# Narrow attention in 64x64 and 32-column array tiles, with probabilities normalised ahead of their transposes

## The chip, the cores and the metric

The kernel runs on the 8 cores of one Trainium2 chip as one program; each core works on its own eighth of the batch and nothing is exchanged. The metric is the device time in microseconds of the slowest core. The profile shows one execution on that core, with TensorE (PE, and PEld for its weight loads), VectorE (DVE), ScalarE (ACT), GpSimd (POOL) and SyncE (SP), which issues the loads.

## The reference

The input is x and a context, both 64 sequences x 64 tokens x 256 features in float32, and a byte mask over the context. Four layers follow: L0 and L1 are cross attentions with 16 heads of 16 features (the narrow ones), L1 with an MLP behind it, L2 is an attention over channels, L3 has two cross attentions with 16 heads of 128 features (the wide ones) and an MLP. The narrow attention is

```python
Q = (hidden_states @ Wq.T).reshape(B, Tt, HEADS, HEAD_DIM).transpose(0, 2, 1, 3)
scores = jnp.einsum('bhtd,bhsd->bhts', Q, K) * scale
attn = jax.nn.softmax(scores, axis=-1)          # 16 heads of 16, 64 x 64 scores each
out = jnp.einsum('bhts,bhsd->bhtd', attn, V)
out = out.transpose(0, 2, 1, 3).reshape(B, Tt, D) @ Wo.T
```

and the result of L0 is x + tanh(gate) * out, of L1 out + residual, then layer norm, MLP and residual again.

## The kernel before

A core has 8 sequences, called units, of 64 tokens; two units are one tile of 128 tokens, four tiles in all, and a half is two tiles (four units). Products that need precision take a high and a low fp32r part of each operand (three products a term, in feature_major and token_major, all recorded at L479). Every engine has its program written out by hand. The narrow stage of both layers is one pipeline of 22 slots (narrow() of each engine): L0's units start in slots 0 to 7, L1's in slots 11 to 18.

For one unit: narrow_score (L595) multiplies a zero-padded query block q_block (two head-quarters of 64 queries side by side, 128 rows) with a masked key block k_block into one of two PSUM banks: 2 matmuls of 128x128 weights and 256 columns. On float32 operands a matmul is recorded as two passes. narrow_find_max on DVE scales and adds the mask bias (L1391) and takes the maximum (L1395); narrow_shift on POOL subtracts it (L1736); narrow_exponent on ACT (L1070); two slots after the scores narrow_turn on TensorE transposes the 128x512 probabilities in four pieces (L605), ACT copies them out (narrow_read_turned, L1076), and one slot later narrow_attend (L625) multiplies them as 128x64 weights with a block of 34 columns of v_block: 32 for two heads and 2 columns of ones, which give the sums of the probabilities. The result is token-major, 64 partitions for each unit. DVE then takes the reciprocal of the sums and multiplies (narrow_head_normal, L1403 and L1405, once for each tile) into x_norm; TensorE transposes a half of it back (narrow_turn_heads, recorded at L463), ACT and DVE make its high and low part (narrow_heads_high L1084, narrow_heads_low L1414), and narrow_project multiplies with the output weights in slot start + 8.

Scores of unit n wait for the bias pass of unit n - 2 (two banks). probs has four buffers, probsT two. Between these steps TensorE has the projections for values, keys and queries of both layers, the transposes of the layer norms (turn_normal), and one filler (a quarter of a kv block of the wide layers, key_or_value, 1.4 us) in slots 6, 8 to 13, 16 and 18 to 21. POOL makes the low parts of the kv blocks in slots 1, 8 and 13 (kv_low_part L1715, then the shift L1721 and the learned key L1729), the deviation of each layer norm (L1694), and the row additions (L1704). ACT makes chain_hi and kv_hi, DVE chain_lo (L1286) of each weight block. The front banks are handed over in the order of the list FRONT.

## Time and profile before

| | us |
|---|---|
| three runs, median (lowest to highest) | 431.91 (431.47 to 432.11) |
| the profiled execution | 431.01 |
| its span on the slowest core | 429.0 |
| spans of all cores | 424.9 to 429.0 |
| TensorE busy in the span | 404.4 |
| DVE, ACT, POOL busy | 252.3, 245.2, 130.0 |

The page gives the busy time of each engine and then the span in 40 slices, each digit a tenth; the narrow stage lies in about slices 3 to 11. The granted clock of TensorE (PEclk) is in tenths of full speed. Busy time of TensorE contains the drain of pipelined matmuls, so the spacing of starts says what a matmul costs, not its duration.

### The profile page before, as it was taken

Reading aid. Unit: us, or ns where it says so; the run is one execution under the profiler, and the core shown is the slowest. Engines: PE = TensorE matmul, PEld = TensorE weight load, DVE = VectorE, ACT = ScalarE, POOL = GpSimd, SP = SyncE. Lnnn points to the kernel's source line nnn. Section 1 sums busy time; section 2 is a strip of 40 time slices with the busy share of each in tenths; the row PEclk is TensorE's granted clock in tenths of the full one; section 3 lists DMA queues with packets and bytes.
Section 4 is the critical chain, followed back from the end, with each engine's and each line's share of the span. In section 5 each row is a group of like instructions: output and inputs, shape, how many; then the busy total and the mean of one; then the engine's idle time right before and its main releaser. Section 6 shows DMA issues by size and latency. Waiting matters only on the chain.

```text
span 429.0 us, 8257 instructions; the slowest of 8 cores (424.9 to 429.0 us)
## 1 busy us (share of the span) xinstructions
PE 404.4 (94%) x3170; PEld 351.8 (82%) x3170; DVE 252.3 (59%) x501; ACT 245.2 (57%) x458; POOL 130.0 (30%) x136
## 2 busy tenths in 40 slices
PE   6888999998999999899999999999899999999897
PEld 5776888787898766678988878898778888878897
DVE  6668678584757546656444553547364536566743
ACT  2767734835676455537554555355556454667662
POOL 3445232732140302326251451343035410111300
PEclk9689999999999999999999999999999999999999
DMA  6947050230124200503032053125110103011001
GB/s 173 281 125 197 2 147 1 42 108 2 50 63 141 93 2 0 196 2 112 15 122 75 2 174 121 56 97 156 64 51 0 50 2 95 34 70 51 0 2 50
DMA packets 9990, 32.41 MB, mean 76 GB/s; under 512 B 1312, under 2 KB 3168, under 8 KB 9952
## 3 DMA queue, kind: packets, MB, share of 16 engines
q1 hardware_dynamic: 9952, 31.88, 23.7%
q8 instruction: 26, 0.43, 0.4%
q14 instruction: 12, 0.10, 0.1%
HBM read 30.31 MB, written 0.52 MB: 72 GB/s over the span
## 4 chain that ended last, share of the span: by engine, by line
PE 61%; issue 17%; DVE 9%; POOL 5%; DMA 4%; ACT 2%; SPq 1%; POOLq 0%; DVEq 0%; ACTq 0%
PE bank L479 29%; PE bank L724 5%; PE bank L884 5%; PE bank L866 4%; PE bank L625 3%; PE bank L595 3%; DMA early_store<-in_ctxT 3%; PE bank L844 2%; POOL probs_wide L1758 2%; DVE x_norm L1329 2%; PE bank L779 2%; DMA chain_raw<-in_chain 1%; PE bank L463 1%; PE bank L856 1%; PE bank L605 1%
## 5 line engine op out<-in xcount | busy, mean ns | idle before, releaser
L1758 POOL TENSOR_TENSOR probs_wide<-exp_wide,inv_sum 128x256 f32<-128x256 f32 x32 | 21.5, 672 | 122.6 <-DVE inv_sum L1573 122.6
L1286 DVE TENSOR_TENSOR chain_lo<-chain_raw,chain_hi 128x1024 fp32r<-128x1024 f32 x28 | 44.2, 1588 | 12.3 <-ACT chain_hi L982 12.3
L1186 ACT ACTIVATE q_wide<-bank,columns 128x512 f32<-128x512 f32 x32 | 22.0, 686 | 37.6 <-PE bank L479 37.4
L479 PE MATMUL bank<-xT_hi,chain_hi 128*128 128x256 f32 (+1 forms) x148 | 39.0, 346 | 3.2 <-DVE chain_lo L1286 2.3
L479 PE MATMUL bank<-xT_lo,chain_hi 128*128 128x256 f32 (+1 forms) x148 | 37.2, 334 | 0.3 <-DVE xT_lo L1343 0.2
L479 PE MATMUL bank<-xT_hi,chain_lo 128*128 128x256 f32 (+1 forms) x148 | 36.8, 330 | 0.0
L982 ACT ACTIVATE chain_hi<-chain_raw 128x1024 fp32r<-128x1024 f32 x28 | 29.2, 1051 | 12.2 <-DMA chain_raw<-in_chain 8.5
L1561 DVE TENSOR_REDUCE row_max<-bank 128x4 f32<-128x260 f32 x32 | 13.6, 424 | 37.9 <-PE bank L844 37.9
L1715 POOL TENSOR_TENSOR kv_lo<-kv_raw,kv_hi 128x1024 fp32r<-128x1024 f32 x11 | 26.3, 2391 | 22.4 <-ACT kv_hi L988 22.2
L1694 POOL TENSOR_TENSOR rstd<-rstd,minus_half 128x2 f32<-128x2 f32 x14 | 10.2, 729 | 72.2 <-DVE rstd L1322 72.2
L479 PE MATMUL bank<-kv_hi,cT_hi 128*128 128x256 f32 x128 | 28.4, 304 | 3.0 <-DVE late_store L1300 0.9
L1579 DVE SCALAR_TENSOR_TENSOR head_lo<-bank,columns,head_hi 128x512 fp32r<-128x512 f32 x26 | 19.5, 751 | 19.1 <-ACT head_hi L1211 19.1
L884 PE MATMUL bank<-chain_hi,head_hi 128*128 128x256 f32 x104 | 30.0, 288 | 0.0
L884 PE MATMUL bank<-chain_lo,head_hi 128*128 128x256 f32 x104 | 29.1, 280 | 0.0
L884 PE MATMUL bank<-chain_hi,head_lo 128*128 128x256 f32 x104 | 29.1, 280 | 0.0
L1736 POOL TENSOR_TENSOR probs<-probs,row_max 128x512 f32<-128x512 f32 x16 | 17.7, 1106 | 35.5 <-DVE row_max L1395 35.5
L479 PEld LDWEIGHTS bank<-xT_lo,chain_hi 128*128 128x128 f32 x148 | 25.3, 193 | 3.6 <-DVE xT_lo L1343 0.9
L1202 ACT ACTIVATE probsT_wide<-bank 64x256 f32<-64x256 f32 x64 | 23.9, 374 | 7.5 <-PE bank L856 6.7
L479 PEld LDWEIGHTS bank<-xT_hi,chain_lo 128*128 128x128 f32 x148 | 25.4, 193 | 2.7
L479 PEld LDWEIGHTS bank<-xT_hi,chain_hi 128*128 128x128 f32 x148 | 23.4, 194 | 5.0 <-DVE chain_lo L1286 2.5
L1192 ACT ACTIVATE exp_wide<-exp_wide 128x260 f32<-128x260 f32 x32 | 13.4, 418 | 23.2 <-DVE exp_wide L1564 23.1
L479 PE MATMUL bank<-kv_lo,cT_hi 128*128 128x256 f32 x128 | 25.7, 282 | 0.0
(199 smaller groups left out, 1120.7 us busy)
## 6 DMA issues: line engine op xcount, KB each, us to landing
chain_raw<-in_chain SPq DMA_DIRECT2D x28, 512.0 KB, 3.9
kv_raw<-in_kv SPq DMA_DIRECT2D x11, 768.0 KB, 4.5
contexts<-in_kv SPq DMA_DIRECT2D x5, 768.0 KB, 5.0
v_there<-v_here SPq DMA_DIRECT2D x8, 128.0 KB, 3.6
rows<-in_rows SPq DMA_DIRECT2D x1, 640.0 KB, 10.1
contexts<-in_ctx SPq DMA_DIRECT2D x2, 256.0 KB, 3.4
x_norm<-in_xT SPq DMA_DIRECT2D x1, 512.0 KB, 8.1
early_store<-in_ctxT SPq DMA_DIRECT2D x1, 512.0 KB, 13.8
```

Of the source, the lines that this page charges most:

```text
L479: mm = pe.matmul(to, stationary(left, k), moving(right, k), start=(n == 0 and k == 0), stop=(n == len(parts) - 1 and k == depth - 1))
L724: mm = pe.matmul(bank[:, first:first + D], left[:, at % HIDDEN_DEPTH, i * HALF + t * P:i * HALF + (t + 1) * P], right[:, (2 * j + i) % 4, ...
L866: mm = pe.matmul(wide_head_bank(i, h)[:, t * P:(t + 1) * P], value_store(u)[:, t, h % 2 * WHD:(h % 2 + 1) * WHD], probsT_wide[:, h % 2, t, ...
L884: mm = pe.matmul(wide_out_banks[s][:, u * D:(u + 1) * D], left[:, t * P:(t + 1) * P], right[:, h % 4, :], start=(h == 0 and u == 0 and k = ...
L982: nc.scalar.activation(chain_hi[:, b % CHAIN_SLOTS, :], chain_raw[:, b % CHAIN_RAW, :], ACT.Identity).then_inc(chain_high, 1)
L1186: nc.scalar.activation(q_wide[:, h % 2, :], front[0][:, :], ACT.Identity, bias=col(f"bq_w{i}", h)).then_inc(front_read[0], 1)
L1202: nc.scalar.activation(probsT_wide[s, h % 2, :, s], turn_bank[s, 0:HALF].rearrange("p (t n) -> p t n", n=SEQ), ACT.Identity).then_inc(w_tu ...
L1286: nc.vector.tensor_tensor(chain_lo[:, at, :], chain_raw[:, b % CHAIN_RAW, :], chain_hi[:, at, :].bitcast(F32), ALU.subtract).then_inc(chai ...
L1579: nc.vector.scalar_tensor_tensor(out=low, in0=wide_head_bank(i, h)[:, :], scalar=col(f"bias_v_w{i}", h), in1=high.bitcast(F32), op0=ALU.ad ...
L1715: nc.gpsimd.tensor_tensor(kv_lo[:, at, :], raw_of(u)[:, 0:BLOCK], kv_hi[:, at, :].bitcast(F32), ALU.subtract).then_inc(kv_low, 1)
L1736: nc.gpsimd.tensor_tensor(probs[:, at, :, :], probs[:, at, :, :], top, ALU.subtract).then_inc(shifted, 1)
L1758: nc.gpsimd.tensor_tensor(probs_wide[:, h % 2, :, :], exp_wide[:, h % 2, :, 0:SEQ], inv, ALU.mult).then_inc(w_normed, 1)
```

## The change

The queries are no longer padded: qT holds them feature-major, and a tile's scores are 16 matmul passes (8 matmuls) of 64 rows and 64 columns of weights, four array tiles in turn: row halves for the two groups of heads, column halves for the two units. Bank 0 then holds the heads of the lower feature half for both units, bank 1 those of the upper half; the scores of a tile wait for the bias passes of the whole tile before. Each of the 128x512 softmax steps is for one bank; the mask comes as 128 x 256 bytes instead of a row of 512 broadcast. After the exponent DVE sums the probabilities and takes the reciprocal (narrow_invert_sums), POOL multiplies (narrow_normalise), and only then are they transposed. The attend has v_block as the weights (128 x 32 for two heads, no ones) and the transposed probabilities as 64 moving columns, with four column tiles in turn; its result is feature-major, so that head normalisation, the transposes of the heads and their place in FRONT fall away, and ACT and DVE read the head banks. The first projection of a layer comes in slot start + 7.

```diff
-PAIR_COLUMNS = 2 * NHD + 2
+PAIR_COLUMNS = 2 * NHD
...
-            q_block, k_block = local("q_block", KT, UNITS, 2, SEQ), local("k_block", KT, UNITS, QH, SEQ)
+            qT, k_block = local("qT", KT, TOK), local("k_block", KT, UNITS, QH, SEQ)
...
-            probs, probsT = local("probs", NARROW_DEPTH, HEADS // 2, SEQ), local("probsT", 2, 4, P)
+            probs, probsT = local("probs", NARROW_DEPTH, HEADS // 2, SEQ), local("probsT", NARROW_DEPTH, 4, P)
...
-            sp.dma_start(mask_bytes[:, :], a["mask"].broadcast_to([P, TOK])).then_inc(mask_loaded, 16)
+            sp.dma_start(mask_bytes[:, :], a["mask"]).then_inc(mask_loaded, 16)
...
-            def narrow_score(g, b):
+            def narrow_score(g, t):
...
-                wait_count(pe, biased, n - 1)
+                wait_count(pe, biased, 2 * n)
                 for m in range(KT):
-                    mm = pe.matmul(score_banks[n % 2][:, m * HALF:(m + 1) * HALF],
-                                   q_block[:, m, b, :, :].rearrange("p h n -> p (h n)"),
-                                   k_block[:, m, b, :, :].rearrange("p h n -> p (h n)"), start=True, stop=True)
+                    for bank, rows_of in zip(score_banks, HALVES):
+                        for half, part in enumerate(HALVES):
+                            b = 2 * t + half
+                            mm = pe.matmul(bank[part, m * HALF:(m + 1) * HALF], qT[rows_of, m, b * SEQ:(b + 1) * SEQ],
+                                           k_block[rows_of, m, b, :, :].rearrange("p h n -> p (h n)"), start=True, stop=True)
...
             def narrow_turn(g, b):
                 n = UNITS * g + b
-                pe.wait_ge(exped, n + 1)
+                pe.wait_ge(normed, n + 1)
...
-            def narrow_attend(g, b):
+            def narrow_attend(g, t):
...
+                for b in (2 * t, 2 * t + 1):
+                    at = b % 4 * SEQ
+                    for m in range(KT):
+                        for j in range(QH):
+                            block, i = 2 * t + j // 2, m * 2 + j % 2
+                            mm = pe.matmul(head_banks[s][j * PAIR_COLUMNS:(j + 1) * PAIR_COLUMNS, m * HALF + at:m * HALF + at + SEQ],
+                                           v_block[:, b, m * QH + j, :],
+                                           probsT[:, block % NARROW_DEPTH, i, b % 2 * SEQ:(b % 2 + 1) * SEQ], start=True, stop=True)
...
-            def narrow_turn_heads(g, s):
...
-                        if 0 <= slot - start < UNITS:
-                            narrow_score(g, slot - start)
+                        if slot - start in range(0, UNITS, 2):
+                            narrow_score(g, (slot - start) // 2)
...
-                        if 0 <= slot - start - 2 < UNITS:
+                        if slot - start in range(4, UNITS + 4, 2):
+                            narrow_attend(g, (slot - start - 4) // 2)
+                        if slot - start in range(2, UNITS + 2):
                             narrow_turn(g, slot - start - 2)
-                        if slot == start + 8 and g == 0:
-                            narrow_project(g, 0)
...
                         if slot == start + 7:
-                            narrow_turn_heads(g, 0)
-                        elif slot == start + 8 and g == 1:
                             narrow_project(g, 0)
...
                 for m in range(KT):
-                    for half, part in enumerate(HALVES):
-                        last = nc.scalar.activation(q_block[part, m, units, half, :],
-                                                    bank[part, m * HALF:(m + 1) * HALF].rearrange("p (b n) -> p b n", n=SEQ),
-                                                    ACT.Identity, bias=col("bq1", m)[part] if g else 0.0)
+                    last = nc.scalar.activation(qT[:, m, part], bank[:, m * HALF:(m + 1) * HALF], ACT.Identity,
+                                                bias=col("bq1", m) if g else 0.0)
...
             def narrow_heads_high(g, s):
-                act.wait_ge(front_full[s], front_use(s, f"heads{g}") + 1)
+                act.wait_ge(attended, TILES * g + HALF_TILES * (s + 1))
...
                     for g, start in enumerate(NARROW_START):
+                        if 0 <= slot - start - 1 < UNITS:
+                            narrow_exponent(g, slot - start - 1)
+                        if slot == start + 6:
+                            narrow_heads_high(g, 0)
                         if 0 <= slot - start - 2 < UNITS:
                             narrow_read_turned(g, slot - start - 2)
-                        if 0 <= slot - start - 1 < UNITS:
-                            narrow_exponent(g, slot - start - 1)
-                        if slot == start + 7:
-                            narrow_heads_high(g, 0)
...
-            def narrow_head_normal(g, t):
...
+            def narrow_invert_sums(g, b):
+                n, at = UNITS * g + b, b % NARROW_DEPTH
+                dve.wait_ge(exped, n + 1)
+                nc.vector.tensor_reduce(row_sum[:, at, :], probs[:, at, :, :], AX.X, ALU.add).then_inc(summed, 1)
+                dve.wait_ge(summed, n + 1)
+                nc.vector.reciprocal(inv_sum[:, at, :], row_sum[:, at, :]).then_inc(inverted, 1)
...
                     for g, start in enumerate(NARROW_START):
-                        if slot - start in (5, 7, 9):
-                            narrow_head_normal(g, (slot - start - 5) // 2)
                         if 0 <= slot - start < UNITS:
                             narrow_find_max(g, slot - start)
+                        if 0 <= slot - start - 1 < UNITS:
+                            narrow_invert_sums(g, slot - start - 1)
...
+            def narrow_normalise(g, b):
+                n, at = UNITS * g + b, b % NARROW_DEPTH
+                pool.wait_ge(inverted, n + 1)
+                inv = inv_sum[:, at, :].rearrange("p (h a) -> p h a", a=1).broadcast_to([P, HEADS // 2, SEQ])
+                nc.gpsimd.tensor_tensor(probs[:, at, :, :], probs[:, at, :, :], inv, ALU.mult).then_inc(normed, 1)
...
                     for g, start in enumerate(NARROW_START):
+                        if 0 <= slot - start - 2 < UNITS:
+                            narrow_normalise(g, slot - start - 2)
                         if 0 <= slot - start < UNITS:
                             narrow_shift(g, slot - start)
...
-            nc.gpsimd.memset(q_block[:].rearrange("p k b h n -> p (k b h n)"), 0.0).then_inc(zeroed, 1)
```

## Rows read from the trace of the kernel before

**Rows 1.** The page: TensorE's busy time, and its granted clock in 40 slices.
```profile
PE 404.4 (94%) x3170; PEld 351.8 (82%) x3170; DVE 252.3 (59%) x501; ACT 245.2 (57%) x458; POOL 130.0 (30%) x136
PEclk9689999999999999999999999999999999999999
```
**Rows 2.** Windows: us, busy (count) of PE, PEld, DVE, ACT, POOL; clock, DMA, GB/s.
```profile
21.40:109.90 88.50, 80.88 (x656) 70.70 (x657) 62.77 (x116) 53.73 (x103) 35.28 (x32) 0.98 0.26 76
24.20:27.60 3.40, 3.40 (x15) 3.22 (x16) 1.49 (x3) 0.62 (x2) 1.05 (x1) 0.50 0.51 163
69.20:98.50 29.30, 28.17 (x232) 24.49 (x232) 21.85 (x39) 16.67 (x30) 15.27 (x14) 1.00 0.18 55
```
**Rows 3.** Chain that ended last, one unit in it: start, us, what.
```profile
45.64 1.05 PE bank L625 x16
46.69 1.06 PE bank L595 x4
47.75 0.44 PE bank L605 x4
```
**Rows 4.** Groups by form on DVE, 21.4 to 109.9: count, busy, mean ns.
```profile
L1395 DVE TENSOR_REDUCE row_max<-probs 128x8 f32<-128x512 f32 x16 | 11.0, 686 | 0.6
...
L1405 DVE TENSOR_TENSOR x_norm<-bank,inv_heads 128x256 f32<-128x256 f32 x8 | 3.4, 424 | 0.3
...
L1403 DVE RECIPROCAL inv_heads<-bank 128x16 f32<-128x16 f32 x8 | 2.0, 253 | 5.0 <-PE bank L625 4.9
```
**Rows 5.** The same groups on POOL and on ACT, same stretch.
```profile
L1736 POOL TENSOR_TENSOR probs<-probs,row_max 128x512 f32<-128x512 f32 x16 | 17.7, 1106 | 35.5 <-DVE row_max L1395 35.5
...
L1070 ACT ACTIVATE probs<-probs 128x512 f32<-128x512 f32 x16 | 10.0, 627 | 4.3 <-POOL probs L1736 4.2
```
**Rows 6.** The tile inv_sum: its reciprocals in the wide layers, min/median/max ns.
```profile
L1573 DVE RECIPROCAL inv_sum<-row_sum x32: 177/178/179, 188.6 to 388.7; 128x4 f32<-128x4 f32 x32
```
**Rows 7.** TensorE's timeline at a wide score: start, us, what.
```profile
245.30 0.73 PE L844 MATMUL bank<-late_store,q_wide 128*64 128x65 f32 x16
245.96 0.50 PE L479 MATMUL bank<-cT_hi,kv_hi 128*128 128x512 f32 x1
```
**Rows 8.** Timelines of DVE and POOL where they meet, and DVE alone.
```profile
56.01 3.21 DVE L1329 TENSOR_SCALAR x_norm<-x,mean_var,rstd 128x256 f32<-128x256 f32 x2 [0.82 <-POOL rstd L1694]
...
103.11 0.73 DVE L1329 TENSOR_SCALAR x_norm<-x,mean_var,rstd 128x256 f32<-128x256 f32 x2 [0.81 <-POOL rstd L1694]
...
55.94 2.40 POOL L1715 TENSOR_TENSOR kv_lo<-kv_raw,kv_hi 128x1024 fp32r<-128x1024 f32 x1
...
59.02 0.27 POOL L1729 COPY early_store<-columns 128x16 f32<-128x16 f32 x1
```
**Rows 9.** Timeline of all engines at the start of the narrow stage.
```profile
14.64 1.04 POOL L1780 TENSOR_TENSOR mask_bias<-mask_bytes,minus_one 128x512 f32<-128x512 uint8 x1 [7.21 <-DMA mask_bytes<-in_mask]
...
18.71 0.50 PE L479 MATMUL bank<-c0T_lo,chain_hi 128*128 128x256 f32 x2 [1.22 <-DVE c0T_lo L1343]
...
21.21 2.83 DVE L1286 TENSOR_TENSOR chain_lo<-chain_raw,chain_hi 128x1024 fp32r<-128x1024 f32 x1
...
24.09 0.72 PE L479 MATMUL bank<-chain_hi,c0T_hi 128*128 128x256 f32 x2 [1.55 <-DVE chain_lo L1286]
```
**Rows 10.** Timelines of TensorE and ACT at the marks of the walk.
```profile
30.32 0.60 PE L605 MATMUL bank<-ident,probs 128*128 128x128 f32 x4
...
51.40 0.49 PE L479 MATMUL bank<-chain_hi,headT_hi 128*128 128x256 f32 x2
...
59.27 0.66 PE L463 MATMUL bank<-ident,x_norm 128*128 128x128 f32 x4 [0.66 <-DVE x_norm L1329]
...
67.72 1.13 PE L595 MATMUL bank<-k_block,q_block 128*128 128x256 f32 x4 [0.18 <-ACT q_block L1031]
...
109.94 0.40 PE L479 MATMUL bank<-xT_hi,chain_hi 128*128 128x256 f32 x2
...
65.75 1.92 ACT L1031 ACTIVATE q_block<-bank,columns 64x256 f32<-64x256 f32 x4 [3.62 <-PE bank L479]
```

More of the change, by code:

```diff
@@ L80 @@
 CHAIN += [("mlp1", "w1", i) for i in range(2)] + [("mlp1", "w2", i) for i in range(2)]
-FRONT = [["ctx0", "k0", "v0", "fold", "k1", "heads0", "out0", "v1", "x1", "q1", "heads1", "out1", "x2", "key",
-          "value", "query"],
-         ["ctx0", "k0", "v0", "heads0", "out0", "v1", "x1", "q1", "heads1", "out1", "x2", "key", "value",
-          "query"]]
+FRONT = [["ctx0", "k0", "v0", "fold", "k1", "out0", "v1", "x1", "q1", "out1", "x2", "key", "value", "query"],
+         ["ctx0", "k0", "v0", "out0", "v1", "x1", "q1", "out1", "x2", "key", "value", "query"]]
 for n in range(2):
@@ L344, in cross_attention_stack @@
             "scored", "biased", "maxed", "shifted", "exped", "turned", "turned_read", "attended"))
-        head_inverted, head_normal, heads_high = (sem(f"narrow_{s}") for s in (
-            "head_inverted", "head_normal", "heads_high"))
+        summed, inverted, normed, heads_high, heads_low = (sem(f"narrow_{s}") for s in (
+            "summed", "inverted", "normed", "heads_high", "heads_low"))
         first_queries_full, first_queries_read = sem("first_queries_full"), [sem(f"first_queries_read{s}") for s in range(2)]
@@ L617, in narrow_attend @@
                     pe.wait_ge(front_read[s], front_use(s, f"v{g}") + 1)
-                if n < 4:
-                    pe.wait_ge(first_queries_read[n // 2], 1)
-                wait_count(pe, head_normal, tile - 1)
-                for m in range(KT):
-                    for half in range(2):
-                        for j in range(2):
-                            pair = m * QH + half * 2 + j
-                            mm = pe.matmul(head_banks[tile % 2][HALVES[b % 2], pair * PAIR_COLUMNS:(pair + 1) * PAIR_COLUMNS],
-                                           probsT[:, b % 2, m * 2 + j, half * SEQ:(half + 1) * SEQ], v_block[:, b, pair, :],
-                                           start=True, stop=True)
+                    if g == 0:
+                        pe.wait_ge(first_queries_read[s], 1)
+                    else:
+                        pe.wait_ge(heads_low, s + 1)
@@ L628, in narrow_attend @@
                 mm.then_inc(attended, 1)
[L630 to L633 removed]
             def narrow_project(g, s):
                 b, hi, lo = chain_weights(f"L{g}", "vo")
+                pe.wait_ge(heads_low, 2 * g + s + 1)
                 pe.wait_ge(front_read[s], front_use(s, f"out{g}"))
@@ L1413, in narrow_heads_low @@
                 for m in range(KT):
-                    last = nc.vector.scalar_tensor_tensor(out=headT_lo[:, m, part], in0=front[s][:, m * HALF:(m + 1) * HALF],
+                    last = nc.vector.scalar_tensor_tensor(out=headT_lo[:, m, part], in0=head_banks[s][:, m * HALF:(m + 1) * HALF],
                                                           scalar=col("bv1", m) if g else 0.0,
                                                           in1=headT_hi[:, m, part].bitcast(F32), op0=ALU.add, op1=ALU.subtract)
-                last.then_inc(front_read[s], 1)
+                last.then_inc(heads_low, 1)
             def narrow_add(g, r):
@@ L1631, in _ @@
             chain_low_part(1)
-            dve.wait_ge(zeroed, 2)
-            for j, part in enumerate(HALVES):
-                nc.vector.memset(v_block[part, :, :, 2 * NHD + j:2 * NHD + j + 1].rearrange("p b h n -> p b (h n)"), 1.0).then_inc(ones_set, 1)
             dve.wait_ge(bk_ready, 1)
```

81 lines of the change are left out of this document (30 added, 51 removed).

## The prediction

> **What bounds the kernel now.** I read the page first, for shares and clock, then one window over the narrow attention, then the chain of waits in it, then the groups and timelines of each engine. On the page the reader is to see a TensorE busy nearly throughout, at full granted clock but for the first slices, and in the window DVE as the next [rows 1, 2]. From the first narrow score (21.4 us) to the first product of the MLP (109.9) lie 88.5 us; TensorE is busy in 80.9 of them, DVE in 62.8, ACT in 53.7, POOL in 35.3 [rows 2]. The chain there is TensorE in its own order: attend 1.05, scores 1.06, transposes 0.44 for one unit of 64 tokens [rows 3]. So time taken from TensorE is worth its full price only as long as no other engine becomes the one that is late, and the change gives work to DVE and POOL.
>
> **Scores.** Before, a unit is 4 passes (2 matmuls of two passes) at 0.215 us, 0.86 us, and 1.06 with what it takes to turn from the 64-column work before it [rows 3]; two units are 2.12. After, two units are 16 passes of 256 columns in 64x64 tiles. If all four tiles work at once, four groups of 0.215 are 0.86, and with 0.20 for the turn of tile shape 1.06; if only two column tiles do, 1.72 + 0.20; if none does, 3.44 + 0.20. The nearest row is the wide score: 16 passes of 65 columns, alternating two column tiles, start within the 0.66 us up to the next product, 0.041 each, while the narrow attend, all in one column tile, needs 1.05/16 = 0.066 each although it streams 34 columns [rows 3, 7]. So column tiles do run side by side on two streams; row tiles side by side no row shows. I take four at once, since a pair of row halves reads no more partitions than one full pass. The Trainium skill, page TensorEngine Tiling (Array Packing), section Tiling Modes, counts 64x64 as four independent tiles and says that a change of tiling mode drains the engine; no run here shows the four.
>
> **Attend.** Before, 16 passes a unit, 1.05 [rows 3]; a tile of two units 2.10. After, 32 passes a tile, over four column tiles of 32, weights half as wide, 64 columns moving. Bounds: 32 x 0.066 = 2.1 (no overlap), 32 x 0.041 = 1.3 (two at once), half of that with four. I take 0.7 + 0.1 for the turn. The Trainium skill, page TensorE: Matmul & The Clock Gate, section Part 3: Packing small matmuls, says that weight loads overlap running matmuls only where the row group differs; these four share theirs, and by that rule the attend would stay at the 2.1 and the saving of this part would be nothing. The wide score goes against it: it too shares one row group, and reaches 0.041 a pass.
>
> **TensorE's sum.** Eight tiles x (2.12 - 1.06 + 2.10 - 0.80) = 18.9, and four head transposes (16 matmuls, by the 0.44 for four [rows 3]) 1.8: 20.7 us less work in the stretch, 80.9 to about 60.
>
> **What DVE gets.** Per unit a sum over 128x512 and a reciprocal of 128x8: the maximum of that shape takes 0.686 [rows 4], the nearest reciprocal 0.178 [rows 6]; 0.86 x 16 = 13.8. It loses eight head normalisations, 8 x (0.253 + 0.424) = 5.4 [rows 4], and one memset of two. DVE goes from 62.8 to about 71, of which per unit 0.69 + 0.69 + 0.86 = 2.24 in a row.
>
> **What POOL gets.** 16 multiplications of the shift's shape, 1.04 each (its group's mean is 1.106) [rows 5]: 35.3 to 52. The long ones stand ahead of them in POOL's order: the kv remainder of 2.40 with its shift and learned key, 55.94 to 59.29 or 3.4 together [rows 8], in slots 1, 8 and 13; two row additions; the deviation of x1 and x2. A multiplication behind one of these keeps the unit's transposes on TensorE waiting, and with them all that stands behind (projections, fillers). Its SBUF reads also meet DVE's: x_norm took 3.21 for two at 56.01 while POOL ran the kv remainder [rows 8], where a pair with POOL idle takes 0.73, at 103.11 [rows 8]. The Trainium skill, page SBUF — State Buffer, section Who interferes with whom, calls it an exclusive lock held for the whole instruction; this row fits it.
>
> **New waits in order.** (1) A tile's scores take both score banks, so they wait for the bias pass of the whole tile before, not for the one before last; hidden behind the 0.60 + 0.86 that DVE has left to do, as long as the scores take under some 1.4. (2) DVE waits for the exponent before its sum; behind it stand heads_low, layer norm and chain_lo. (3) ACT's heads_high now waits in slot 6 for the attend, with read_turned behind it. (4) TensorE's turn waits for the multiplication. One unit's way from the maximum to its transposes is 1.04 (shift) + 0.52 to 0.63 (exponent) [rows 5] + 0.86 + 1.04 = 3.5, where it was 1.6; the heads' way back to the projection is shorter by 0.25 + 0.42 [rows 4] and the 0.44 of the transposes.
>
> **Start.** The mask is half as wide: two POOL passes of 1.04 become 0.52 and the maximum over it, of a shape that takes 0.69 [rows 4], becomes 0.35 [rows 9]. That is 1.4 off what holds c0T_lo, of which TensorE, which idles 1.22 for c0T_lo, can use 1.2 [rows 9]. chain_lo of block 1, which ran 2.83 against POOL, now comes 1.3 earlier and may get in ahead of POOL's cT_lo: the value product starts at 21.45 to 23.5, before 24.09 [rows 9]. I take the first. q_block's memset was covered by POOL's wait for the statistics: nothing. The mask's load is in the same place of SP's queue: nothing.
>
> **Walk through the slots**, each engine in its order, with these durations and 0.05 from one engine to the next. First transposes: POOL's kv group ends at 30.35, multiplication 31.4, turn 31.45, before 30.32 [rows 10]. From there a slot costs what DVE and the ring of ACT and POOL need, 2.4 to 4.5, and TensorE stands idle between. Projection (0,0): the sums and exponents of unit 6 stand ahead of heads_low, 51.1 (before 51.40). Layer norm and the same kv remainder on POOL: x1's transposes 59.6 (59.27). From there TensorE counts again: turn 7, filler, one attend instead of two, next queries; query copies 0.9 (two of 128x256, as headT_hi's) instead of four in 1.92 [rows 10]: first score of L1 66.25 (67.72), projection (0,1) 67.45 (69.20, where the third stretch of rows 2 begins). From there to projection (1,0), where it ends, DVE was busy 21.9 of 29.3 us [rows 2]; with three head normalisations less and seven sums more it has 21.9 - 2.0 + 6.0 = 25.9, and waits three times for exponents that stand behind query copies and kv halves: 97.7 (98.54). The tail: the last multiplication comes after x2's deviation, at 103.7; turn 7, x2's transposes 104.2, one attend instead of two, no head normalisation and transposes: first MLP product 107.15, before 109.94 [rows 10]. That is 2.8 earlier. Of the 20.7 us taken from TensorE, 18 turn into its waiting.
>
> **The clock.** A stretch after a wait of 2.5 us ran at half clock, 24.2 to 27.6 at 0.50 [rows 2], and products there took twice as long. The walk has TensorE waiting 3 to 5 us before 31.4 and again before projection (0,0), where 1.43 at half clock becomes 2.65 on the path: 1.2, of which I count half, 0.6. Sum: -2.8 + 0.6 = -2.2. The profiled run took 431.01 for a span of 429.0, so 428.8; the median of the runs is 0.9 above it: 431.9 - 2.2 = **429.7**. What follows the narrow stage is bound by TensorE and carries it over.
>
> **Rivals.** (A) More is kept: DVE's queue is overlapped better than in my walk, in L1 above all, so that the stretch comes near DVE's 71 plus stalls as they are now in TensorE (7.6): 79 + 3 = 82 in place of 88.5, 425.5. For it: TensorE has 28 us of slack. Against: the order is fixed and the ring has 3.5 us per unit. (B) Gaps cost clock in full, also for fillers and key products: 1.2 to 2.5 more, 431 to 432.5, no change. (C) Slower, by POOL's order: the multiplication stands behind kv remainders of 3.4 us in three places (units 0, 7 and 1 of L1) and two row additions of 1.3. My walk hides about half of these 12.8 behind ACT and DVE. If none is hidden, and each moves DVE's and ACT's next unit too, 6.4 is added: 436. It decides from the point where the multiplication's wait for POOL is longer than the 1.4 us in which DVE works on the next maximum. For it: POOL before had no step between exponent and transposes; against: it is idle 53 of 88.5 us. (D) The change doesn't do what it says: row tiles don't overlap. Scores 1.92 a tile pass the 1.4 of DVE's cover: 7 x 0.5 = 3.5, giving 433.2; serial, 3.64 a tile: 7 x 2.2 = 15, giving 445. For it: no row shows row tiles side by side. (E) The attend's column tiles don't overlap in their weight loads: 8 x (2.1 - 0.8) = 10.4 of TensorE's saving are gone, but only the attends of the last tiles of each layer stand on the path, 2 x 1.3 = 2.6: 432.3. The rule of the Trainium skill, page TensorE: Matmul & The Clock Gate, would do this; the wide score at 0.041 a pass speaks against it [rows 3, 7].
>
> **Numbers.** Forecast (428 to 431) 0.42, A 0.10, B 0.14, C 0.20, D 0.10, E 0.04 (half same, half slower). The range reaches into A and over C and the milder D: 425 to 436. About 0.2% is what a measurement of this kernel can tell from no change; so faster 0.52, same 0.16, slower 0.32.
>
> **What would show it.** Score passes of a tile within about 1.1 us (four at once), 1.9 or 3.6 for D; attend within 0.8; TensorE busy near 60 of the stretch and its idle time put down to POOL's probs (the multiplication) or DVE's headT_lo; DVE near 71; the first MLP product near 107. It is wrong if scores take over 1.4 a tile, if the first turn comes after 33, or if the granted clock is half in more than two stretches after 28.

## The result and the profile after

The kernel after takes 439.7 us (437.38 to 441.86), the kernel before 431.7 beside it: a ratio of 1.0187, interval 1.013 to 1.0243, slower by some 8 us (6 to 10). The forecast was 429.7 with a range up to 436. Medians and ratios here leave out the executions in which the cores of one die ran at a lower granted clock and took longer. The profiled execution took 437.38 for a span of 435.6. First the page of after, TensorE's busy time and granted clock, against [rows 1]:

```profile
PE 392.4 (90%) x3218; PEld 336.6 (77%) x3218; DVE 257.0 (59%) x515; ACT 240.8 (55%) x450; POOL 143.8 (33%) x151
PEclk9777899779999999999999998999999999999999
```

TensorE is busy 12 us less and the kernel is longer. The clock row is below 9 in slices 2 to 5, 8, 9 and 28, before only in 2 and 3. Then the windows of after (columns as in [rows 2]): the stage from its first score to the first MLP product, the stretch of L1 from projection (0,1) to (1,0), and two stretches at half clock:

```profile
19.60:113.40 93.80, 68.03 (x706) 54.44 (x705) 65.56 (x129) 50.16 (x96) 49.18 (x47) 0.87 0.23 69
70.00:102.80 32.80, 22.94 (x216) 18.00 (x212) 25.72 (x49) 14.82 (x27) 21.19 (x21) 0.84 0.16 49
...
51.20:54.60 3.40, 3.40 (x15) 3.21 (x16) 2.86 (x4) 0.20 (x1) 0.33 (x1) 0.50 0.22 75
...
85.40:92.20 6.80, 5.15 (x58) 3.54 (x59) 3.10 (x5) 2.09 (x4) 4.82 (x6) 0.50 0.35 118
```

The stage took 93.8 us, before 88.5 [rows 2]. DVE and POOL are busy 65.6 and 49.2, less than forecast (71 and 52); TensorE is busy 68.0 where 60 were forecast, with 23.8 us at half clock (from 27.3 to 37.5, 51.2 to 54.6, 78.5 to 81.9 and 85.4 to 92.2) against 3.4, and idle 25.8, near the 28 that the forecast left it. The marks of the walk, from TensorE's timeline of after, against [rows 10]: turn(0), projection (0,0), x1's transposes, the first score of L1, projection (1,0), the first MLP product:

```profile
29.54 0.48 PE L606 MATMUL bank<-ident,probs 128*128 128x128 f32 x1 [4.76 <-POOL probs L1718]
...
51.08 0.69 PE L477 MATMUL bank<-chain_hi,headT_hi 128*128 128x256 f32 x2 [2.51 <-DVE headT_lo L1395]
...
61.16 0.30 PE L461 MATMUL bank<-ident,x_norm 128*128 128x128 f32 x1
...
68.99 0.45 PE L597 MATMUL bank<-k_block,qT 64*64 64x256 f32 x4
...
102.85 0.39 PE L477 MATMUL bank<-chain_hi,headT_hi 128*128 128x256 f32 x1 [0.90 <-DVE headT_lo L1395]
...
113.41 0.40 PE L477 MATMUL bank<-xT_hi,chain_hi 128*128 128x256 f32 x2
```

The walk had 31.45, 51.1, 59.6, 66.25, 97.7 and 107.15. It holds to 51 us and is then late by 1.6, 2.7, 5.2 and 6.3.

Core 1 of before is a poor measure for this, as it was the last of its eight cores at the first MLP product (109.94, the others 105.8 to 108.9). So here is the start of that product as a mean over the eight cores, and the mean of their spans, each from one profiled execution; the kernels are those of the experiments below:

| kernel | first MLP product, mean | span, mean |
|---|---|---|
| before | 107.6 | 427.3 |
| after | 113.0 | 433.4 |
| after, waits filled | 112.2 | 432.2 |
| after, POOL's order changed | 110.8 | 430.3 |
| after, multiplication on DVE | 117.2 | 436.9 |
| after, product of the multiplication unread | 110.0 | 429.8 |
| after, no multiplication | 105.2 | 425.3 |
| after, no multiplication and no sums | 100.3 | 417.0 |
| before with the step | 123.6 | 443.1 |
| before with the tiles | 104.5 | 424.6 |
| before with the tiles, 28 fillings | 103.8 | 424.5 |

By this mean the stage of after ends 5.4 us later than before's, and the spans are 6.1 longer. The tiles themselves, from the same timeline, and the groups of after in the stage (a mean can hold stretches at both clocks):

```profile
95.81 1.09 PE L597 MATMUL bank<-k_block,qT 64*64 64x256 f32 x16 [0.31 <-DVE probs L1378]
96.84 0.65 PE L626 MATMUL bank<-probsT,v_block 128*32 128x64 f32 x32
```

```profile
L606 PE MATMUL bank<-ident,probs 128*128 128x128 f32 x64 | 12.7, 331 | 16.2 <-POOL probs L1718 16.2
...
L1387 DVE TENSOR_REDUCE row_sum<-probs 128x8 f32<-128x512 f32 x16 | 10.9, 679 | 6.3 <-ACT probs L1057 6.3
...
L1389 DVE RECIPROCAL inv_sum<-row_sum 128x8 f32<-128x8 f32 x16 | 3.2, 203 | 0.6
...
L1718 POOL TENSOR_TENSOR probs<-probs,inv_sum 128x512 f32<-128x512 f32 x16 | 17.8, 1112 | 1.5 <-DVE inv_sum L1389 1.5
```

A tile's 16 score passes take 1.03 up to the next instruction, its 32 attend passes under 0.65, sum, reciprocal and multiplication 0.68, 0.20 and 1.11: each is near the size that it was given (the multiplication 0.07 longer, the attend 0.15 shorter). What is new is 16.2 us of TensorE's idle time ahead of the transposes, all put down to POOL's multiplication. In before the same group, 21.4 to 109.9, had none:

```profile
L605 PE MATMUL bank<-ident,probs 128*128 128x128 f32 x64 | 9.7, 274 | 0.0
```

Where it stood in POOL's order shows the timeline of after in L1, POOL first, then the reciprocal that it needed and the transposes that needed it:

```profile
80.47 1.28 POOL L1680 TENSOR_TENSOR x<-x,rows 128x512 f32<-128x512 f32 x1
...
82.81 2.37 POOL L1691 TENSOR_TENSOR kv_lo<-kv_raw,kv_hi 128x1024 fp32r<-128x1024 f32 x1 [1.06 <-ACT kv_hi L978]
...
85.14 0.72 POOL L1697 TENSOR_TENSOR kv_shift<-kv_raw 128x256 f32<-128x256 f32 x1
...
85.95 1.04 POOL L1718 TENSOR_TENSOR probs<-probs,inv_sum 128x512 f32<-128x512 f32 x1
```

```profile
81.15 0.20 DVE L1389 RECIPROCAL inv_sum<-row_sum 128x8 f32<-128x8 f32 x1
...
87.05 1.12 PE L606 MATMUL bank<-ident,probs 128*128 128x128 f32 x4 [3.26 <-POOL probs L1718]
```

The inverse sums are there at 81.35; the multiplication starts 4.6 us later, behind a row addition, a wait for ACT's kv_hi and the kv group, and TensorE stands 3.26 us and then goes on at half clock.

### The profile page after: what moved, and what is told of

Its sections match the earlier page's. It is cut to its first block, busy times and chain, and to the rows that moved or that the text cites. A ratio compares the mean times of both kernels' runs of the same rounds, so it can differ in the third digit from the quotient of the medians.

```text
span 435.6 us, 8355 instructions; the slowest of 8 cores (431.1 to 435.6 us)
## 1 busy us (share of the span) xinstructions
PE 392.4 (90%) x3218; PEld 336.6 (77%) x3218; DVE 257.0 (59%) x515; ACT 240.8 (55%) x450; POOL 143.8 (33%) x151
## 4 chain that ended last, share of the span: by engine, by line
PE 55%; issue 18%; DVE 10%; POOL 7%; ACT 4%; DMA 4%; SPq 0%; POOLq 0%; ACTq 0%; DVEq 0%
PE bank L477 29%; PE bank L714 5%; PE bank L874 5%; PE bank L856 4%; PE bank L834 2%; POOL kv_lo L1691 2%; POOL probs_wide L1742 2%; PE bank L769 2%; DMA x_norm<-in_xT 2%; DMA chain_raw<-in_chain 2%; DVE x_norm L1316 2%; PE bank L846 1%; POOL kv_shift L1697 1%; PE bank L606 1%; PE bank L788 1%
## 5 line engine op out<-in xcount | busy, mean ns | idle before, releaser
L1273 DVE TENSOR_TENSOR chain_lo<-chain_raw,chain_hi 128x1024 fp32r<-128x1024 f32 x28 | 41.6, 1493 | 14.4 <-ACT chain_hi L972 14.4
L606 PE MATMUL bank<-ident,probs 128*128 128x128 f32 x64 | 12.7, 331 | 16.2 <-POOL probs L1718 16.2
L477 PEld LDWEIGHTS bank<-kv_hi,cT_hi 128*128 128x128 f32 x128 | 20.3, 196 | 8.5 <-DVE late_store L1287 3.2
```

What stands on the lines that cost most here:

```text
L477: mm = pe.matmul(to, stationary(left, k), moving(right, k), start=(n == 0 and k == 0), stop=(n == len(parts) - 1 and k == depth - 1))
L606: mm = pe.transpose(turn_bank[:, i * P:(i + 1) * P], probs[:, b % NARROW_DEPTH, 2 * i:2 * i + 2, :].rearrange("p h n -> p (h n)"), ident[: ...
L1273: nc.vector.tensor_tensor(chain_lo[:, at, :], chain_raw[:, b % CHAIN_RAW, :], chain_hi[:, at, :].bitcast(F32), ALU.subtract).then_inc(chai ...
```

## Experiments

All differences in us below are differences of ratios to the kernel before, times 431.7, which is how kernels of different sets are compared. By the intervals of the two ratios a difference from after is uncertain by some 2.6 us either way, one between two other kernels by 1 to 2. Every window shown is 19.6 to 113.4 us of core 1. It isn't the whole stage of each kernel, but the same stretch of time, so a kernel that is further on does more work in it.

**The clock alone.** In after, products of the identity into the transposes' bank fill TensorE's longest waits.

```diff
+BUSY = {(0, 0): 18, (0, 3): 8, (0, 5): 3, (0, 7): 4, (1, 1): 12, (1, 3): 3, (1, 5): 3}
 def narrow_turn(g, b):
     wait_count(pe, turned_read, n)
+    keep_busy(BUSY.get((g, b), 0))
     pe.wait_ge(normed, n + 1)
 def narrow_project(g, s):
+    if (g, s) == (0, 0):
+        pe.wait_ge(turned_read, 6)
+        keep_busy(8)
     pe.wait_ge(heads_low, 2 * g + s + 1)
```

> The changed kernel with products of the identity with itself put on TensorE in its longest waits (18 ahead of L0's first transposes, 8 ahead of projection (0,0), 3 to 12 ahead of five others; two passes of about 0.11 us each), so that it does not stand idle. They go into the transposes' bank, which is free there. Theory A (the waits are dear because the granted clock falls behind them: 23.9 us at half clock in the changed kernel's narrow stage on core 1, against 3.4 before): the half-clock stretches after 27 us go, and the time falls by 3 to 5 us, to 435 to 437. Theory B (the waits themselves, behind POOL and DVE, are the loss): the clock is full and the time moves by less than 1.5 us, 438 to 440.

Measured 436.4, ratio 1.0111 (1.0092 to 1.0131), 3.3 us better than after, as the theory of the clock had it. The window, then the group of the filling and that of the transposes:

```profile
19.60:113.40 93.80, 78.01 (x837) 65.59 (x836) 66.99 (x133) 51.63 (x99) 49.80 (x48) 0.96 0.25 71
```

```profile
L604 PE MATMUL bank<-ident 128*128 128x128 f32 x118 | 16.3, 295 | 2.5 <-ACT probsT L1072 2.5
L612 PE MATMUL bank<-ident,probs 128*128 128x128 f32 x64 | 10.2, 282 | 5.4 <-POOL probs L1727 5.4
```

Without the filling TensorE is busy 61.7 (78.0 - 16.3), near the 60 of the forecast: of the 8 us of "too much work" in after, 6.3 were the half clock. But giving it back brings 3.3 of time, and less than that in the stage. On core 1 the first MLP product starts at 112.41, where after has 113.41, and by the mean of the cores it gains 0.8:

```profile
112.41 0.40 PE L478 MATMUL bank<-xT_hi,chain_hi 128*128 128x256 f32 x2
```

What is left of the 3.3 arises later or is noise. In the stage most of the time that the clock gives back turns into waiting, and some of it the filling itself takes.

**The step in pieces.** Three kernels from after: no multiplication; no multiplication and no sums; and the multiplication done in its place, but into a buffer that nothing reads. (There DVE also waits for the multiplication of four units before; it never stood for it on core 1.)

```diff
 def narrow_turn(g, b):                       # all three
-    pe.wait_ge(normed, n + 1)
+    pe.wait_ge(exped, n + 1)
 # POOL's narrow(), first and second kernel
-    narrow_normalise(g, slot - start - 2)
 # DVE's narrow(), second kernel
-    narrow_invert_sums(g, slot - start - 1)
 # POOL, third kernel: tensor_tensor(spare_probs, probs, inv, ALU.mult)
```

> The changed kernel without POOL's 16 multiplications; the transposes wait for the exponent as they did before the change, DVE still makes sums and reciprocals that nobody reads. The probabilities are left unnormalised. Theory of POOL's queue (the multiplication stands behind kv remainders and row additions and keeps the transposes): TensorE's waits at the transposes go, the clock with them: 424 to 429. Rival, DVE's load (16 x 0.87 us in its order): most of the loss stays, 434 to 438. Rival, the array tiles (turning the tile shape costs more than the passes save): 436 to 440.

> The same without the sums and reciprocals on DVE as well: the new tiles of scores and values with no normalisation at all, neither ahead of the transposes nor behind the attend. It shows what the tiles alone can give. POOL's queue: 1 to 3 us under the kernel that drops the multiplication alone. DVE's load: 8 or more under it. Array tiles as the cause: still at 432 or above.

> The kernel after, with the multiplication still done on POOL at the same place, but into a spare buffer that nothing reads, while the transposes wait for the exponentials alone (so the output lacks the normalisation of this stage). It parts the two ways in which the multiplication can cost: by its turn in the path of each block, or by the time that it takes on POOL. Leaving it out altogether gave 429.9, with it after is at 437.4 to 441.9. Theory of the path (a block waits for sums, reciprocal, semaphore and POOL's turn before it can be transposed): nearly all of the 9.8 us goes, 430 to 432. Theory of POOL's load (16 times 1.04 us delay the shifts of the blocks behind them): most of it stays, 435 to 439.

Measured: 429.7, ratio 0.9946 (0.9924 to 0.9967); 421.4, 0.9769 (0.9746 to 0.9793); 433.9, 1.0034 (1.0021 to 1.0046). So from after, the wait for the multiplication's result is worth 6.6 us (1.0187 - 1.0034), its time on POOL 3.8 (to 0.9946), and the sums, which by then nobody waits for, 7.6 (to 0.9769). The first kernel came out 0.7 above the 424 to 429 of its theory of POOL's queue, the third between its two theories (430 to 432, 435 to 439), as both the way and the load cost; and between the first two lie 8 us, which is the theory of DVE's load and not the 1 to 3 of POOL's queue. In the stage alone, by the means of the cores, the three terms are 3.0, 4.8 and 5.0: 2.6 of the 7.6 for the sums arise behind the stage. Windows of the three in this order:

```profile
19.60:113.40 93.80, 71.58 (x758) 58.74 (x758) 70.20 (x145) 55.10 (x105) 34.54 (x33) 0.93 0.25 75
```

```profile
19.60:113.40 93.80, 78.72 (x817) 65.27 (x818) 64.51 (x118) 60.78 (x115) 39.39 (x35) 0.95 0.27 80
```

```profile
19.60:113.40 93.80, 71.25 (x725) 57.82 (x726) 71.15 (x135) 50.48 (x95) 50.85 (x47) 0.87 0.24 70
```

The first has DVE at 70.2 of 93.8 and TensorE's idle time still at 22; without the sums TensorE does 59 more instructions in the same stretch. The 14.1 us of sums and reciprocals (10.9 + 3.2) thus cost half their length on DVE, an engine that looked 30% idle. With the sums went the waits of DVE for the exponent ahead of them, 6.0 us on core 1 in the first of these kernels; how much of the 7.6 is the operations and how much these waits, no run parts.

**POOL's order, and the multiplication's engine.** In the first kernel the multiplication of a unit stands right behind the shift of the next, in the same slot; in the second it is on DVE behind the reciprocal.

```diff
 # POOL's narrow(), first kernel
-    narrow_normalise(g, slot - start - 2)     # ahead of the shift
     narrow_shift(g, slot - start)
+    narrow_normalise(g, slot - start - 1)
 # second kernel, in DVE's narrow_invert_sums
+    dve.wait_ge(inverted, n + 1)
+    nc.vector.tensor_tensor(probs[:, at, :, :], probs[:, at, :, :], inv, ALU.mult).then_inc(normed, 1)
```

> The kernel after with one change of order on POOL: the multiplication of a block stands right behind the shift of the next block in the same slot, ahead of the deviation, the row additions and the kv remainders, in place of the head of the following slot. No work is added or removed. Theory of POOL's queue: the kv group (remainder 2.4 us and shift, three times in this stage) and the row additions no longer stand ahead of a multiplication, the turns come up to 3 us earlier three times, and the kernel is 3 to 6 us faster than after (433 to 436). Theory of load (the added sums on VectorE and the added multiplications on POOL have no free time to lie in, wherever they stand): within 1.5 us of after (436.5 to 440), because the shift of the next block but one is now held by the multiplication's wait for the sums. The kernel whose multiplication nobody waits for was at 429.9, which is the floor of what an order can give.

> The kernel after with the multiplication of the probabilities on VectorE, right behind the reciprocal, in place of POOL. Theory of POOL's queue: the kv remainders and row additions no longer delay a multiplication, and VectorE's operation is shorter than POOL's 1.04 us; with some 0.6 us more for each of 16 blocks on VectorE the time falls to 434 to 437. Theory of load: VectorE already sets the pace of this stage (leaving out its sums gave 8.6 us), so 16 more operations of about 0.6 to 0.7 us add 5 us or more to it, while POOL's share goes: between 438 and 444, no gain over after (437.4 to 441.9).

Measured 435.8, ratio 1.0084 (1.0055 to 1.0113), and 441.1, 1.0216 (1.0192 to 1.0241). Order alone is worth 4.4 us (2.2 of them by the end of the stage, mean of the cores), as the theory of POOL's queue had it; with the multiplication on DVE nothing is gained, as the theory of load had it. POOL's timeline in the first kernel, and DVE beside its last row:

```profile
78.95 1.05 POOL L1712 TENSOR_TENSOR probs<-probs,row_max 128x512 f32<-128x512 f32 x1 [2.17 <-DVE row_max L1382]
80.91 1.04 POOL L1718 TENSOR_TENSOR probs<-probs,inv_sum 128x512 f32<-128x512 f32 x1 [0.92 <-DVE inv_sum L1389]
...
83.61 2.36 POOL L1691 TENSOR_TENSOR kv_lo<-kv_raw,kv_hi 128x1024 fp32r<-128x1024 f32 x1
...
87.74 2.03 POOL L1718 TENSOR_TENSOR probs<-probs,inv_sum 128x512 f32<-128x512 f32 x1
```

```profile
86.77 2.10 DVE L1273 TENSOR_TENSOR chain_lo<-chain_raw,chain_hi 128x1024 fp32r<-128x1024 f32 x1 [0.51 <-ACT chain_hi L972]
```

The multiplication now runs at 80.91, ahead of the kv group, and POOL waits for its sums (0.92) where it stood 4.6 us behind. Most of what is left isn't POOL's order. With the multiplication on DVE the time of the slowest core can't be told from after's (1.0216 against 1.013 to 1.0243), but by the mean of the cores the stage ends 4.2 us later than after's: DVE is busy 74.6 of 93.8 there, at a granted clock of 0.80:

```profile
19.60:113.40 93.80, 67.95 (x643) 53.16 (x642) 74.64 (x144) 46.17 (x89) 32.48 (x30) 0.80 0.24 70
```

**The step without the tiles, and the tiles without the step.** First: the kernel before with sums, reciprocal and multiplication added ahead of the transposes (the head normalisation stays, the ones columns' sums are then one; ACT reads the transposes behind the exponent of its slot, as after does). Second: the kernel before with scores in four 64x64 tiles from plain queries, the half mask, and attend a tile at a time over two column tiles of 64, with ones columns, head normalisation and head transposes as before.

```diff
 # first kernel, narrow_turn(g, b); DVE's and POOL's narrow()
-    pe.wait_ge(exped, n + 1)
+    pe.wait_ge(normed, n + 1)
+    narrow_invert_sums(g, slot - start - 1)
+    narrow_normalise(g, slot - start - 2)
 # second kernel, narrow_score(g, t)
+    for m in range(KT):
+        for bank, rows_of in zip(score_banks, HALVES):
+            for half, part in enumerate(HALVES):
+                b = 2 * t + half
+                pe.matmul(bank[part, m * HALF:(m + 1) * HALF], qT[rows_of, m, b * SEQ:(b + 1) * SEQ], k_block[rows_of, m, b, ...])
 # narrow_attend(g, t): for m, for j, for b in (2 * t, 2 * t + 1):
+    pe.matmul(head_banks[n % 2][HALVES[b % 2], pair columns], probsT[:, block % NARROW_DEPTH, i, ...], v_block[:, b, pair, :])
```

> The kernel before with the normalisation added ahead of the transposes (sum and reciprocal on DVE, multiplication on POOL, ACT's exponent ahead of its read of the transposes), its matmuls and its own head normalisation left as they are, so the result is the same. If the step is the cause of the loss, it is slower than before by 8 to 14 us (440 to 446), since TensorE has nothing taken from it. If the new tiles are the cause, it stays within 3 us of before.

> The part of the change that only takes work from TensorE, on the kernel before: scores in four 64x64 tiles with the queries copied as two halves, values in two column tiles of 64 (the even block of a tile above, the odd below), but the probabilities go to their transposes unnormalised, the sums come out of ones columns beside the values, VectorE divides the heads and TensorE turns them, as before. No part of the output is left out. Theory that the layout is good and the step bad: scores give back 0.8 to 1.0 us for each of 8 tiles and the values a little; a third to two thirds of some 8 to 11 us survives as in the kernel before: 424 to 429, faster than both kernels. Rival, that TensorE's work was never what the stage waits for (its gaps just grow, and its clock falls in them): within 1.5 us of before, 430 to 433.

Measured 448.6, ratio 1.0396 (1.0377 to 1.0415), and 430.3, 0.9962 (0.9935 to 0.9989). The second's window and TensorE's largest waits in it:

```profile
19.60:113.40 93.80, 77.58 (x796) 65.71 (x794) 70.47 (x133) 56.81 (x108) 36.66 (x33) 0.96 0.25 75
```

```profile
PE bank L599 <- DVE probs L1390: 4.3, 2, 2.5
PE bank L479 <- DVE chain_lo L1285: 3.2, 2, 2.4
PE bank L608 <- ACT probs L1069: 3.1, 3, 1.8
```

The first is 17.1 us slower than before, more than the 8 to 14 expected of the step as the cause; no run says where the excess comes from. The tiles alone make the kernel 1.6 us faster (3.1 by the end of the stage, mean of the cores), the upper edge of its rival's band and outside the 424 to 429 expected; the step on top of them makes it 9.7 slower. Against the kernel without any normalisation (0.9769), the old way costs 8.3 us and the new one 18.0; with the old way go the other differences between the two ways, the attend's column tiles and the head transposes.

**Both score banks at once.** The tiles' scores wait until DVE has read both banks. Here they are issued for one bank, one unit a slot, on the kernel with the tiles alone and on after.

```diff
+bank, rows_of = score_banks[b % 2], HALVES[b % 2]
 for m in range(KT):
-    for bank, rows_of in zip(score_banks, HALVES):
-        for half, part in enumerate(HALVES):
+    for half, part in enumerate(HALVES):
```

> The kernel before with the tiles alone, but the scores issued for one score bank at a time, one unit in each slot as in the kernel before (row tiles of one half of the partitions, two products side by side), where the tiles of all four quarters fill both banks at once and so wait until VectorE has read both. Theory that the pair of banks costs time (the last score tile of L1 stood idle 2.6 us for VectorE's scaling of the unit before, while nothing was prepared for VectorE to go on with): 426.5 to 429 although the scores take up to twice as long on TensorE (8 more times 0.5 to 1.0 us of work). Rival, that what is lost by two tiles in place of four outweighs it: 430 to 434.

> The same one change on the kernel after: scores issued for one score bank at a time, one unit in each slot, all else as in after (437.4 to 441.9). Theory that filling both banks at once, and not the step alone, makes VectorE and POOL wait: 2 to 5 us faster than after, 434 to 437. Rival, that in after the scores are never late because VectorE's and POOL's added steps set the pace: within 1.5 us of after or slower, 437.5 to 442.

Measured 434.0, ratio 1.0026 (0.9999 to 1.0053), against 0.9962; and 439.6, 1.0151 (1.012 to 1.0181), where after has 1.013 to 1.0243. Two units in the timeline of the first:

```profile
70.59 1.08 PE L599 MATMUL bank<-k_block,qT 64*64 64x256 f32 x8
...
74.62 1.08 PE L599 MATMUL bank<-k_block,qT 64*64 64x256 f32 x8
```

8 passes in one row half take 1.08, as long as 16 in both: the second row half is free, and giving it up adds 8 x 1.07 = 8.6 us of TensorE work, and 2.8 us of time in the first kernel, a miss of the gain expected. On after nothing can be told: the intervals overlap, and its scores waited for DVE only 0.5 us in all. Whether the shared wait costs anything by itself stays open: the run changed the wait and the work together.

**A version that beats both.** The tiles alone, with the identity's products in four waits of TensorE; 69 of them (16, 20, 11, 22), then 28.

```diff
 # 28: 6 ahead of turn(1), 9 ahead of L1's keys, 4 and 9 ahead of the last score tile of L0 and of L1
+keep_busy(turns, count)
```

> The kernel before with the tiles alone (430.3, with 10 to 24 us at half clock in this stage, by core) and products of the identity with itself into the transposes' bank in four of TensorE's longest idle stretches: 16 ahead of the second transposes (idle 1.8 us), 20 ahead of the key products of L1 (2.4), 11 ahead of the fourth score tile (1.2 to 1.7), 22 ahead of the last score tile of L1 (2.6). The extra work fills stretches that are idle anyway. Theory that the clock takes back part of what the tiles give: granted clock of the cores rises to 0.985 to 0.995, time 426.5 to 429. Rival, that the half-clock stretches lie where TensorE isn't the bound, or that the filling delays what it stands ahead of: 429.5 to 432.

> The tiles alone with less filling: 28 products of the identity with itself in place of 69 (6, 9, 4 and 9 at the same four places). In the run with 69 each took 0.23 us, 15.8 us in all, where the idle stretches they stand in came to 8.5 us; the clock stayed high (no half-clock stretch between 20 and 110 us) and the time rose by 8 us. 28 take 6.4 us at full clock, less than the idle stretches. Theory that the clock takes back part of what the tiles give, and that the 69 merely overfilled: no or few half-clock stretches after 35 us, 426 to 429. Rival, that TensorE's half clock costs nothing in this kernel because the stage waits for VectorE's and ScalarE's chain of each block anyway: 429.5 to 432, like the tiles without filling (430.3).

Measured 438.6 with 69, ratio 1.015 (1.0119 to 1.018), a miss of the expectation in size and sign, and 428.9 with 28, ratio 0.9902 (0.9872 to 0.9931), the fastest of the kernels that leave nothing out. The group of the filling with 69 (core 3, 19 to 108 us), then with 28 and the window of that kernel:

```profile
L612 PE MATMUL bank<-ident 128*128 128x128 f32 x138 | 16.4, 278 | 4.0 <-ACT probsT L1088 4.0
```

```profile
L612 PE MATMUL bank<-ident 128*128 128x128 f32 x56 | 7.3, 282 | 4.0 <-ACT probsT L1088 4.0
...
19.60:113.40 93.80, 82.86 (x861) 70.51 (x860) 70.20 (x134) 57.47 (x112) 37.20 (x34) 1.00 0.27 78
```

An identity product has two passes and takes 0.24 us (16.4 / 69); the first sizing took one for half of that, so it laid 16.4 us into waits of some 8.5 and paid the excess in full, at full clock. 28 fit: granted clock 1.00 in the window, 2.6 us better than the unfilled tiles, intervals just apart. The gain is one of the late cores. By the mean of the cores the stage ends only 0.7 earlier (103.8 against 104.5), and on core 1, shown here, it ends later, at 103.88 against 102.39; but the last core is at 104.72 where it was at 106.24.

## Why the prediction was wrong

**The step that failed** is the walk through the slots, from projection (0,0) on. Its term that was mis-sized and that a run of its own shows is POOL's order: of the kv groups and row additions "my walk hides about half", and they weren't hidden. The rest of the miss lies in the same walk, in what DVE's new place in each unit's way costs, and, for some 3 us on the profiled core, behind the stage; the runs don't part it further.

- Tile shapes and the added operations, one by one: right. 1.03 and 0.65 a tile against 1.06 and 0.8, and 61.7 us of TensorE work at nearly full clock against 60. Rivals D and E are refuted. The Trainium skill, page TensorEngine Tiling (Array Packing), section Tiling Modes, counts 64x64 as four independent tiles; by the 16 passes in the time of 8, the trace agrees. Its page TensorE: Matmul & The Clock Gate, section Part 3: Packing small matmuls, overlaps weight loads only across row groups; 32 attend passes of one row group in 0.65 go against it.
- Start and L0 to 51.08: right at its end, the first turn even 1.9 earlier than forecast.
- POOL's order: in L1 the multiplication stood 4.6 us behind the sums it needed, with a row addition, a wait and the kv group ahead of it. L1, 70.01 to 102.85, took 32.8 us where the walk had 30.25. Order alone gave 4.4 back. This is rival C, mechanism and place as written, and its 6.4 holds the measured size.
- The clock, "I count half, 0.6": the number of half-clock stretches was wrong, and by the prediction's own sign (more than two after 28). There were 23.8 us of it, not one stretch. The walk looked for it behind long waits only. The 2.5 us that it gave for the wait in before was 1.55 by [rows 9], and in after the stretch from 78.5 to 81.9 came behind 1.85. What it cost is less sure: the filled kernel gives back 3.3 of time, which rival B's upper end (0.6 + 2.5) nearly has, but 0.8 by the end of the stage, close to the 0.6. So the small price may be right while its reason was not.

```profile
77.50 0.66 PE L461 MATMUL bank<-ident,x_norm 128*128 128x128 f32 x4 [1.85 <-DVE x_norm L1316]
```

- "DVE goes to about 71": it was 65.6 busy, and even so its new work cost time. DVE's sums stand in the ring of each unit (maximum, shift, exponent, sum, next scale), and with nobody waiting for them they cost 7.6, 5.0 of it in the stage. The walk counts them in the length of its slots and gives them no price of their own, so which part of them it missed can't be said.
- The rivals were given as alternatives and need not be. B and C together are 429.7 + 6.4 + 1.2 to 2.5, 437 to 439, which holds the profiled 437.4 and ends 1 us below the median. The range ended at C alone. That the sum comes so near is partly luck, as the stage shows less of B and of C than these prices.
- "What follows the narrow stage is bound by TensorE and carries it over": on core 1 the stage is 3.5 later at its end (113.41 against 109.94), the span 6.6 longer. The other 3.1 arise at 262 us, where TensorE waits 2.68 for DVE's late_store and then runs at half clock to 266.3; in the profiled execution of before this core had no such stretch. TensorE's timeline of after there:

```profile
262.29 0.51 PE L477 MATMUL bank<-kv_hi,cT_hi 128*128 128x256 f32 x2 [2.68 <-DVE late_store L1287]
```

Only three of after's eight cores have it, one of before's. Whether the change causes it, by other arrival times, no run here settles. By the mean of all cores the stage is 5.4 later and the span 6.1 longer, so there most of it is carried over.

Where did the 20.7 us taken from TensorE go? The layout kept 1.6 of them (4.2 with its waits filled). The step spent 9.7: 6.6 for the result's way through POOL, 3.8 for its time there and 7.6 for the sums, less 8.3 for what it replaced (the head normalisation and transposes). That the terms close is no check: they are differences of the same ratios.

## What to carry to other kernels

Price an added step by the order of the engine that gets it and by the ring that each block runs through, not by that engine's idle share: 14 us of sums on an engine 30% idle cost 7.6, with the waits ahead of them. Look for the longest instruction that can stand ahead of it in that order. A change that takes work from TensorE and gives waits in return can also pay with the clock behind them: 23.8 us at half clock here, where 3.4 were. Give this its own term, fill the waits to measure it, and look at every core, since the slowest sets the time; let rivals that don't exclude each other add up when the range is drawn. Parts that come in one change can have opposite signs: here the tiles were worth having and the step was not.

## What the runs showed of the hardware

- Four 64x64 tiles of fp32 run side by side: 16 passes of 256 columns in 1.09 us, and 8 passes that use one row half in 1.08.
- Four column tiles of 32 that share one row group take 0.65 us for 32 passes of 64 columns, 0.020 a pass, half of the wide score's 0.041 over two [rows 7].
- Products that compute nothing raise the granted clock (0.96 to 1.00 in the window) and can pay, if they fit in the wait: 28 were worth 2.6 us of time, through the late cores, and 69 cost 8.
- TensorE's granted clock fell to half behind waits of 1.55 (before, 24.09) and 1.85 us (after, 77.50), and not only behind the longest ones; on cores 0 and 4 of after it stayed full behind waits of 1.67 and 1.68 at 261.
- POOL's operations with two inputs and DVE's two-input remainder slow each other: 2.03 us for the multiplication and 2.10 for the remainder where they meet, against means of 1.11 and 1.42 in after. The remainder had also met POOL's shift (86.74, 1.05 us). The Trainium skill, page SBUF — State Buffer, section Who interferes with whom, names the shared port pair and its lock; this row agrees.
